# Storing the finished items from GpSimd's DMA queue in place of SP's

**Profiler page.** One profiled execution on the slowest core, in us unless ns is written; L12 is line 12 of the kernel. 1 busy time (PEld: TensorE's weight loads), 2 busy tenths in 40 slices (PEclk: granted clock), 3 DMA queues, 4 the chain that ended last, 5 costly groups with the idle time before them and its releaser, 6 DMA issues.

```text
span 1916.7 us, 54557 instructions
## 1 busy us (share of the span) xinstructions
PE 1839.5 (96%) x21126; PEld 1373.7 (72%) x21126; DVE 1708.4 (89%) x4013; ACT 1776.0 (93%) x4353; POOL 1303.4 (68%) x1567
## 2 busy tenths in 40 slices
PE   0689999999999999999999999999999999999998
PEld 0267777777777777777777777777777777777776
DVE  6699999999999999999999999999999999999984
ACT  0699999999999999999999999999999999999993
POOL 3467676776777776767767767767677677677662
PEclk7799999999999999999999999999999999999999
DMA  3366666766667666667666666676666766667753
GB/s 108 73 119 123 133 123 128 133 118 134 129 123 134 125 129 132 122 128 131 121 130 133 123 132 126 127 135 117 133 129 121 134 128 126 131 123 127 132 106 74
DMA packets 753889, 237.31 MB, mean 124 GB/s; under 512 B 717536, under 2 KB 752864, under 8 KB 753632
## 3 DMA queue, kind: packets, MB, share of 16 engines
q1 hardware_dynamic: 753632, 233.83, 64.1%
HBM read 31.61 MB, written 25.17 MB: 30 GB/s over the span
## 4 chain that ended last, share of the span: by engine, by line
PE 92%; DVE 3%; ACT 2%; DMA 2%; issue 1%; POOL 1%; SPq 0%; POOLq 0%; DVEq 0%; ACTq 0%
PE ps L645 14%; PE ps L648 13%; PE ps L646 13%; PE ps L682 9%; PE ps L698 6%; PE ps L711 4%; PE ps L750 4%; PE ps L667 3%; PE ps L664 3%; PE ps L661 3%; PE ps L740 3%; PE ps L743 3%; PE ps L737 3%; PE ps L695 2%; PE ps L713 2%; PE ps L640 2%
## 5 line engine op out<-in xcount | busy, mean ns | idle before, releaser
L300 POOL TENSOR_TENSOR eh<-fexp,hq 128x384 f32<-128x384 f32 x128 | 208.7, 1630 | 228.7 <-DVE fexp L546 228.7
L344 ACT ACTIVATE lk<-lk,mx 128x128 f32<-128x128 f32 x1024 | 312.2, 394 | 0.0
L645 PE MATMUL ps<-whi,h0T 128*128 128x384 f16 x768 | 253.9, 331 | 35.2 <-DMA h0T<-h0n 35.2
L646 PE MATMUL ps<-wlo,h0T 128*128 128x384 f16 x768 | 252.5, 329 | 0.0
L307 POOL TENSOR_TENSOR h0n<-h,h0n 128x384 f16<-128x384 f32 x128 | 117.3, 916 | 192.8 <-ACT h0n L390 192.8
L385 ACT ACTIVATE p<-ps,mx 128x128 f32<-128x128 f32 x768 | 211.8, 389 | 1.7 <-DVE mx L533 1.7
L494 DVE SCALAR_TENSOR_TENSOR qkT<-ps,inv,qkb 128x768 f32<-128x768 f32 x128 | 130.2, 1017 | 86.9 <-PE ps L667 86.9
L682 PE MATMUL ps<-vp,p1T 128*128 128x65 f32 x1536 | 196.1, 277 | 0.9 <-ACT p1T L412 0.9
L682 PEld LDWEIGHTS ps<-vp,p1T 128*128 128x128 f32 x1536 | 181.3, 192 | 1.3 <-ACT p1T L412 1.1
L400 ACT ACTIVATE lk<-lk,mx 128x128 f32<-128x128 f32 x512 | 169.2, 449 | 4.6 <-DVE mx L580 4.6
L648 PE MATMUL ps<-whi,h0T 128*128 128x384 f16 x768 | 169.0, 330 | 0.0
(11 more groups left out here) (156 smaller groups left out, 6738.1 us busy)
## 6 DMA issues: line engine op xcount, KB each, us to landing
xin<-in_x SPq DMA_DIRECT2D x128, 192.0 KB, 2.9
out_x<-res SPq DMA_DIRECT2D x128, 192.0 KB, 2.3
rows_d<-sdT SPq DMA_DIRECT2D x384, 2.0 KB
adj<-in_adj SPq DMA_DIRECT2D x16, 128.0 KB, 2.3
h0T<-h0n SPq DMA_TRANSPOSE x128, 2.7
p0Tb<-p0m SPq DMA_TRANSPOSE x128, 3.3
p0Ta<-p0n SPq DMA_TRANSPOSE x128, 4.6
h1T<-h1n SPq DMA_TRANSPOSE x128, 2.9
```

The source lines that it names most:

```text
L300: nc.gpsimd.tensor_tensor(eh[:, g % 2, :], fexp[:, g % 2, :], hq[:, g % 4, :], ALU.subtract).then_inc(s["eh"], 1)
L344: last = nc.scalar.activation(lk[:, g % 3, h, :], lk[:, g % 3, h, :], ACT.Exp, bias=mx0[:, g % 2, h:h + 1])
L645: mm(dst, xT[:, 0, c, :], whi[:, w, c, :], start=(c == 0), stop=False)
L646: mm(dst, xT[:, 0, c, :], wlo[:, w, c, :], start=False, stop=False)
```

**Timings so far.**

| | before |
|---|---|
| time, median of 3 runs | 1921.86 us (1921.81 to 1921.94) |
| the profiled execution's own time | 1918.69 us |
| its span | 1916.7 us |
| TensorE (PE) busy | 1839.5 us, 96% |
| ScalarE (ACT) busy | 1776.0 us, 93% |
| VectorE (DVE) busy | 1708.4 us, 89% |
| GpSimd (POOL) busy | 1303.4 us, 68% |
| store `out_x<-res`, issued from SP | 128 times 192 KB, 2.3 us from issue to landing |
| HBM traffic | 30 GB/s over the span |

**Reference program.**

```python
h = relu(layernorm(x))
hw = einsum('bnd,ade->bane', h, W)                   # 12 heads of 32
attn = tanh(hw) @ w_src + (tanh(hw) @ w_dst).T       # leaky ReLU 0.2
attn = softmax(where(adj, attn, -999))
feat = elu(attn @ hw + b)
gate = sigmoid(h @ H_w.T + H_b)
x = x + gate * feat + (1 - gate) * h
h = relu(layernorm(x))
q, k, v = h @ Wq + bq, h @ Wk + bk, h @ Wv + bv      # 6 heads of 64
ctx = softmax(q @ k.T / 8 + where(adj, 0, -9e15)) @ v
x = x + ctx @ Wf + bf
```

**Change tried.** SP's program loses the store of item t - 9; GpSimd's program gets it, in the same step, between the pieces h0_lo and mask. The wait for `res` and the semaphore that the store raises stay as they are.

```diff
@@ SP @@
                     after(sp, "cx_lo", g)
                     sp.dma_start_transpose(cxT[:, g % 2].rearrange("p q c n -> p (q c) n"),
                                            cxn[:, g % 2].rearrange("p q d -> p (q d)")).then_inc(cxT_moved[g % 2], 16)
-                if 0 <= t - 9 < NB:
-                    g = t - 9
-                    after(sp, "res", g)
-                    sp.dma_start(out[g], res[:, g % 2, :]).then_inc(stored[g % 2], 16)
                 if 0 <= t - 3 < NB:
                     g = t - 3
                     after(sp, "p0Tb_lo", g)
@@ GpSimd @@
                     after(pool, "h0_hi", g)
                     nc.gpsimd.tensor_tensor(h0n[:, g % 2, 1], h0[:, g % 3, :], h0n[:, g % 2, 0], ALU.subtract).then_inc(s["h0_lo"], 1)
+                if 0 <= t - 9 < NB:
+                    g = t - 9
+                    after(pool, "res", g)
+                    nc.gpsimd.dma_start(out[g], res[:, g % 2, :]).then_inc(stored[g % 2], 16)
                 if 0 <= t - 1 < NB:
                     g = t - 1
                     if g % 8 == 0:
```

**Predicted.** TensorE, busy 96%, was taken to bound the kernel. A 1 us slip against 1.03 us of slack gave 0 to 13 us in 128 steps, plus 1 us at the end: likeliest about +3 us, 1925 us, range 1919 to 1965.

**Effect.** Run time stayed within half a per cent, up by 0.21%.

| | before | after |
|---|---|---|
| time, median | 1921.18 us (10 runs, 1919.33 to 1922.62) | 1925.22 us (10 runs, 1923.29 to 1926.85) |
| ratio to before | | 1.0021, 95% interval 1.0011 to 1.0030 |
| the profiled execution: time, span | 1918.69, 1916.7 us | 1926.85, 1924.8 us |
| VectorE, GpSimd busy | 1708.4, 1303.4 us | 1727.7, 1374.0 us |
| TensorE, ScalarE busy | 1839.5, 1776.0 us | 1843.5, 1776.5 us |

The change costs 4.0 us. GpSimd's busy time after holds its 128 issues of the store, 78.5 us in all; those of SP are not counted before. The profiled execution of after is the longest of its ten and that of before is shorter than all ten of its timed runs, so the difference of the two spans, 8.1 us, is more than the change's. Where each part of it stands in the trace tells what belongs to the change.

A forecast was written before the change was run, and what follows sets the result against it.

The forecast's parts named there:

- within 0.2%: Outcome case for the whole kernel: time after the change within 0.2% of the time before; chance 0.47.
- slower: Outcome case for the whole kernel: the change makes it slower; chance 0.46, against 0.07 for faster.
- What bounds the kernel: TensorE, busy 96% of the span, was said to bound it; one issue less per step on SP gives back next to nothing.
- The price of the issue: Descriptor work for 192 KB in GpSimd's stream behind h0_lo: estimated 1 us, about twice a one-column instruction's 0.55 us.
- The slip through rstd, nmr and res: Behind the store rstd1 has nearly no slack, so VectorE's nmr1 and res slip by about the full 1 us.
- The slack of 1.03 us at TensorE's L639: From res's end at 1011.52 to L639's start at 1012.55; it was set against the slip of 1 us.
- VectorE's wait for TensorE's L667: VectorE's waits of 0.69 us here and 0.44 us for L682 were to take up the rest of the slip.
- 0 to 0.1 us lost per step, 0 to 13 us in all: Loss over 128 steps, from a slip of 1 us against 1.03 us of slack.
- The way to a clear loss: Descriptor work takes 1.4 us or waits behind VectorE's memory use; TensorE waits some 0.4 us per step: +50 us, 1972 us.
- 1 us at the very end: The very last store, now from GpSimd, was to cost perhaps 1 us more.
- TensorE's wait for the transposed operand cxT: Taken as hardly a wait, 4.3 us in all, so freeing the SP queue gives back next to nothing.
- likeliest about +3 us: Likeliest total change, from 0 to 13 us over 128 steps and 1 us at the end.

**Why the prediction was right in the time and half wrong in the reasons.**

The time was 1925.22 us against 1925.0 predicted, and the direction and range held. The sum that led there did not hold term by term. The ratio of 1.0021 lies on the border of the two cases that got nearly the same chance, within 0.2% (0.47) and slower (0.46).

- **What bounds the kernel** (TensorE, busy 96%): right. Steady steps take 14.24 us before and after, and the 0.58 us of issue that SP's queue was rid of in each step gave back nothing.
- **The price of the issue** (estimated 1 us, from twice GpSimd's one-column instruction): this is the term that was mis-sized. The trace has 0.61 us, and 0.69 us from the issue's start to the next instruction. By the Trainium skill, DMA: Bandwidth & Descriptors, section "Latency and other measured facts", the first byte comes about 1 us after a DMA on this path. No trace here shows a first byte, and what the sum needed was how long GpSimd is held.
- **The slip through rstd, nmr and res** (about 1 us; the store delays GpSimd's rstd, and with it VectorE's nmr and res): right in its path, half the size. VectorE waits 0.39 us more for rstd and res slips by 0.47 us against TensorE.
- **The slack of 1.03 us at TensorE's L639**, the first matmul that overwrites the bank that res is read from: right. 0.55 us of it are left. VectorE's wait for TensorE's L667 falls from 0.69 to 0.15 us, as forecast.
- **0 to 0.1 us lost per step, 0 to 13 us in all**: wrong as a cause. Nothing is lost per step in the traces; the slip costs 0.49 us once, when it sets in, and 0.30 us of that come back in the drain. With the stores of the last 15 items put back on SP the kernel took 1922.14 us, a ratio of 1.0003 (0.9995 to 1.0012), though 113 steps still had the slip.
- **The way to a clear loss** (an issue of 1.4 us, or one held up by VectorE, in every step: 1972 us, which is outside the stated range): didn't come. The longest of the 128 issues is the first, 0.87 us.
- **1 us at the very end**: right, 0.99 us in the traces from the last res to the end. It is too small to be shown by the timed runs alone. The prediction took TensorE's wait for the transposed operand cxT (4.3 us in all) as one that hardly counts. All but 0.6 us of it is one wait in the last step, where nothing hides it, and with the second-to-last store issued beside the last transpose it grew by 0.65 us.
- **What the prediction didn't have, and what the loss is mainly made of**: GpSimd stands still for 2.02 us, once, ahead of the 114th DMA of its queue, and TensorE stands still for 1.48 us with it. In the profiled execution this costs 3.14 us, 2.09 for the stop and 1.05 for a stretch of 3.5 us at a granted clock of 0.52 behind it. That it is the cause, and that it goes by the number of DMAs, is shown by the runs: with the stores of items 100 to 112 on SP, so that the queue reached its 114th DMA only in the drain, the kernel took 1921.68 us, a ratio of 1.0002 (0.9993 to 1.0011), with 115 stores still issued from GpSimd. With ten early items stored twice, the stall came before the 104th item's store, the 114th DMA, and the place in the program where it had been took an ordinary 14.24 us. With only the last two items on SP the stall stayed and the kernel took 1924.66 us, 1.0019 (1.0010 to 1.0028). 3.1 us for the stall and 1.0 us for the last store make 4.1, and the medians differ by 4.0; but that it fits so well is partly chance. The last step adds 0.65 us or more, and one of the five traces with a stall in the steady steps has it at 1.66 us in place of 3.1 to 3.2.

That the forecast of "likeliest about +3 us" was close is luck: a loss spread over steps was expected, and one event came. For another number of items the two would differ: with 113 items or fewer nothing of the stall would be there, by the count shown here, and only the end would cost something.

What the queue does at its 114th DMA is not settled. The Trainium skill, DMA: Bandwidth & Descriptors, section "SWDGE vs HWDGE vs iDMA", says that for DMAs issued on this path GpSimd itself writes the descriptors into rings in SBUF. A guess is that it waits there for free places in its ring; no run here shows the ring. Two runs don't fit a plain count. With all stores at the end of GpSimd's step the 114th came without a wait. With ten loads of the same size ahead of the loop, each pair waited for, the stall came at the 124th DMA, which is the 114th of the loop. That idle time behind a store renews the count was tried with one store in mid-run (1926.41 us, the stall unmoved) and is refuted in that form. Idle time shortly ahead of the critical DMA doesn't hide it either: with items 100 to 112 stored from SP, GpSimd idled 5.02 us behind its 112th store and 3.04 us behind its 113th, and still stood 2.78 us ahead of the 114th. Why the stores at the end of the step had no stall is open.

The last step took 5.81 us before and 7.45 us after. TensorE's wait for the last transposed operand tells one part. It was 3.70 to 3.74 us in the four traces in which no store of GpSimd's was issued beside that transpose (the kernel before, those with the last 15 or the last two items on SP, and the one in which the 114th DMA was held back in the drain), and 4.36 to 4.54 us in the other five. So 0.65 us belong to the store's new place. The other 1.0 us are the clock's: the matmuls behind the wait ran at half clock from their first in all but two traces, also in two in which the wait was only 3.7 us, and the granted clock fell in them without the change too (0.64 in the last 6 us before). How much of this the change brings about is open. With all stores at the end of GpSimd's step the kernel took 1923.44 us, 1.0011 (1.0002 to 1.0020), without any stall and with steady steps of 14.24 us, so the drain is likely a second, smaller cause beside the stall.

**What to carry to other kernels.**

Where a DMA issue moves into a busy engine's stream, look for the next result behind it that another engine waits for, and set the issue's length against the slack at the bounding engine, not against the engine's idle share: here 0.6 us went into 1.03 us of slack and cost nothing per step. Then look through all steps of the profile after for the one that is longer than the others: the start times of one instruction per step show it at once, and an average over 128 steps hides it. Look at the drain as well: a wait that is small in total can be a single one at the very end, where nothing hides what is added to it. When a total agrees with a forecast, check its terms all the same.

**What the runs showed of the hardware.**

- Issuing a store of 192 KB (128 x 384 f32) held GpSimd for 0.61 us; the same issue held SP's queue for 0.58 us (medians). From the start of the last res to the end of the run, GpSimd's path took 0.99 us longer.
- GpSimd's queue stood still once for 2.02 us, ahead of the 114th DMA issued in the loop, in five of the six kernels that issued that many in the steady steps, wherever that fell in the program (the sixth had its stores at the end of the step). In a kernel that reached its 114th only in the drain, GpSimd stood 2.78 us ahead of it there. No other DMA in the steady steps had such a wait.
- Behind a stop of 1.48 us on TensorE the granted clock was 0.52, half speed, for 3.5 us, and the delay of 2.09 us grew to 3.14. In three more traces it fell as well (to 0.51, to 0.55, and to 0.70 and 0.84 in two neighbouring stretches), and the two steps cost 3.07 to 3.22 us. In the fifth the clock stayed at 1.00 behind a stop of 1.49 us, 0.44 us were made good in the next step, and the cost was 1.66 us.
- A store of 192 KB issued from GpSimd within 0.1 us of a DMA transpose on SP's queue went with a wait of 4.36 to 4.54 us for the transposed operand in five traces, where it was 3.70 to 3.74 us in the four without such a store.
- The fill of the pipeline, ahead of the first store, differed by 1.4 us between two executions of the same instructions, as the clock fell once more in one: such differences are of the size of the effect studied here, and only the place in the trace tells them apart.
